# Four graph layers on one core: late tiles of the first aggregation go to GpSimd, and other work changes its place

## What was changed

- Tiles 4 to 7 of the first aggregation are copied by GpSimd (`widen_late`), behind its degree work, in all eight graphs. They have a semaphore of their own, `widened_late`; SP's waits and TensorE's follow it.
- ScalarE makes step tiles up to 24 instead of 20 before it copies the first aggregation's sums. The masks 0 to 2 of the next graph are made between the copies of the projections, mask 3 at the step's end.
- TensorE makes guard products 0 to 2 of the next graph before the second aggregation and product 3 after it, where it made product 0; `groups_of` says the same. Products 4 to 7 stay.
- VectorE runs guards 0 to 3 of the next graph at the step's end, after the splits of layer 3's rows, and before layer 3's output. `largest_si` and the casts stand ahead of these splits. The last layernorm of `older`, its statistics and application, moves from the attention stage behind the minima of head 2, together with both copies of the mask sums. Head 3's minima come before layer 1's output.
- GpSimd's `rstd_of(3)` moves behind `widen_late`, SP's stores behind `turn_older`.

```diff
--- before.py
+++ after.py
@@ -97,9 +97,7 @@
             seq += of(0, ("xT", 0), ("q", 0), ("v", 0))
-        if n < 2:
-            seq += of(n, ("s", 0))
-        seq += of(n, *[("s", t) for t in range(1, 5)])
+        seq += of(n, *[("s", t) for t in range(0 if n < 2 else 4, 5)])
         for t in range(T):
@@ -114,10 +112,9 @@
                 + of(n, ("sj", 0)) + of(n + 1, ("v", 0))
-        seq += of(n - 1, ("out3", 0))
-        if n > 0:
-            seq += of(n + 1, ("s", 0))
-        return seq + of(n - 1, ("out3", 1))
+        early = n > 0
+        seq += of(n + 1, *[("s", t) for t in range(3) if early]) + of(n - 1, ("out3", 0))
+        return seq + of(n + 1, *[("s", t) for t in (3,) if early]) + of(n - 1, ("out3", 1))
@@ -249,6 +246,7 @@
         widened = {n: sem(f"{n}_widened") for n in ("agg1", "agg3")}
+        widened_late = sem("widened_late")
         wide_used = sem("wide_used")
@@ -394,7 +392,7 @@
                 if g.base == 1:
-                    sp.wait_ge(widened["agg1"], T)
+                    sp.wait_ge(widened_late, T // 2)
                 elif g.base > 1:
@@ -407,7 +405,7 @@
                 else:
-                    sp.wait_ge(widened["agg1"], o.count(T, 2 * T))
+                    sp.wait_ge(widened_late, o.count(T // 2, T))
                 for t in range(T):
@@ -419,8 +417,6 @@
                     for h in (2, 3):
-                        if kind == "full" and h == 2 and o.base > 0:
-                            store(o.before())
                         fetch_sj(kind, o, h)
@@ -431,6 +427,8 @@
                         turn_older(kind, o)
+                    if kind == "full" and o.base > 0:
+                        store(o.before())
                     spread_sj(g)
@@ -533,12 +531,16 @@
                         values_of(kind, o, n)
-                    if kind == "full" and n == 1 and (o.base > 0):
-                        rstd_of(3, o.before())
                     if 1 + SPLIT_BY_DVE[kind] <= n < pieces + 1:
...
                         take_off(kind, o, n - 2, 1, 2, middle_made, low_made)
+
+            def widen_late(g):
+                pool.wait_ge(turned, g.count(16 * T, 16 * T))
+                for t in range(T // 2, T):
+                    pool.wait_ge(wide_used, wide_used_by("agg1", g, t))
+                    pool.tensor_copy(wide[:, t % (T // 2), :], adjT[:, t, :]).then_inc(widened_late, 1)
@@ -557,6 +559,9 @@
                     degree_of(g)
+                    widen_late(g)
+                    if kind == "full" and o.base > 0:
+                        rstd_of(3, o.before())
                     for k in range(2):
@@ -699,23 +704,25 @@
                     else:
-                        made = steps_until(20)
-                    widen(g, "agg1", range(4, T))
+                        made = steps_until(24)
                     take_sums("agg1", g, agg1T)
...
                     following = Graph(g.base + 1)
+                    masks = kind == "full" and following.base < NB
                     for name, graph, k in (("x2T", g, 0), ("xT", following, 0), ("wh", g, 0), ("wh", g, 1),
...
                         if graph.base < NB:
-                            take_group(kind, graph if name != "sj" else g, name, k)
+                            take_group(kind, graph, name, k)
+                        if masks and name in ("xT", "q", "v"):
+                            make_maskb(following, [("xT", "q", "v").index(name)])
                 if kind != "first":
...
                 if kind == "full" and g.base < NB - 1:
-                    make_maskb(Graph(g.base + 1), range(0, 4))
+                    make_maskb(Graph(g.base + 1), range(3, 4))
@@ -1034,21 +1041,20 @@
                     cast_q(g)
-                guards(kind, g, range(0, 4))
                 if kind == "first":
+                    guards(kind, g, range(0, 4))
                     make_first_maskb(1)
...
                 else:
+                    if g.base == 1:
+                        guards(kind, g, range(0, 4))
                     guards(kind, g, range(4, 5))
...
                     mins(kind, o, 0, range(0, 2))
-                    if finish:
-                        norm_stats(3, older, x_of(older), 0)
-                        norm_stats(3, older, x_of(older), 1)
                     guards(kind, g, range(7, T))
@@ -1059,9 +1065,6 @@
                     take_part(kind, o, 1, 1)
-                    if finish:
-                        norm_apply(3, older, x_of(older), 0)
-                        norm_apply(3, older, x_of(older), 1)
                     mins(kind, o, 0, range(7, T))
@@ -1070,33 +1073,41 @@
                     mins(kind, o, 1, range(4, T))
-                    sums_of_masks(kind, o, 0)
                 norm_apply(0, g, x_of(g), 1)
...
                 if kind == "full":
-                    mins(kind, o, 2, range(0, 4))
+                    mins(kind, o, 2)
+                    if finish:
+                        norm_stats(3, older, x_of(older), 0)
+                        norm_stats(3, older, x_of(older), 1)
+                    sums_of_masks(kind, o, 0)
                     sums_of_masks(kind, o, 1)
-                    mins(kind, o, 2, range(4, T))
+                    if finish:
+                        norm_apply(3, older, x_of(older), 0)
+                        norm_apply(3, older, x_of(older), 1)
                     combine(kind, o, 0)
+                    mins(kind, o, 3)
                 for k in range(2):
...
                 if kind == "full":
-                    mins(kind, o, 3, range(0, 4))
                     combine(kind, o, 1)
-                    mins(kind, o, 3, range(4, T))
                 norm_apply(1, g, x_of(g), 0)
...
                     end_of_heads(kind, o)
+                largest_si(g)
+                following = Graph(g.base + 1)
+                if following.base < NB:
+                    cast_x(following)
+                    cast_q(following)
+                if kind == "full":
                     split_x3(o, 0)
                     split_x3(o, 1)
-                largest_si(g)
-                if g.base < NB - 1:
-                    cast_x(Graph(g.base + 1))
-                    cast_q(Graph(g.base + 1))
-                if kind == "full":
+                    if following.base < NB:
+                        guards(kind, following, range(0, 3))
+                        guards(kind, following, range(3, 4))
                     layer3_out(kind, o, 0)
@@ -1274,7 +1285,11 @@
                 for c, t in early + late:
-                    if c == 0:
+                    if c == 0 and agg == "agg1" and t >= T // 2:
+                        pe.wait_ge(widened_late, of.count(T // 2, t + 1 - T // 2))
+                    elif c == 0 and agg == "agg1":
+                        pe.wait_ge(widened[agg], of.count(T // 2, t + 1))
+                    elif c == 0:
                         pe.wait_ge(widened[agg], of.count(T, t + 1))
@@ -1309,12 +1324,15 @@
                 o = g.before()
+                if g.base < NB - 1:
+                    for t in range(3):
+                        guard_scores(kind, Graph(g.base + 1), t)
                 pe.wait_ge(split3, o.count(6, 3))
...
                 if g.base < NB - 1:
-                    guard_scores(kind, Graph(g.base + 1), 0)
+                    guard_scores(kind, Graph(g.base + 1), 3)
                 times_weights(o, "agg3", "out3", agg3T, b3_s, 1)
@@ -1330,9 +1348,7 @@
                 else:
-                    if g.base < 2:
-                        guard_scores(kind, g, 0)
-                    for t in range(1, 5):
+                    for t in range(0 if g.base < 2 else 4, 5):
                         guard_scores(kind, g, t)
...
                         scores(kind, g, n)
```

## What the kernel has to compute

```python
# layer 0: attention with one head; scores are exponentiated, all 1024 x 1024
q, k, v = x @ Wq.T + bq, x @ Wk.T, x @ Wv.T + bv
ctx = softmax(q @ k.T / sqrt(128) + (1 - adj) * -10000) @ v
# layer 1: mean over neighbours
agg = (adj / adj.sum(-1)) @ x;  out = leaky(agg @ W.T + b, 0.01)
# layer 2: graph attention with 4 heads of 32
e = leaky(s_i + s_j, 0.2), masked by adj; alpha = softmax over i; out_j = sum_i alpha_ij Wh_i
# layer 3: normalised adjacency with diagonal
d = rsqrt(deg(adj + I));  out = (d * (adj + I) * d) @ x @ B
```

## Baseline

| what | value |
|---|---|
| median of three runs | 1005.48 us (1004.79 to 1006.26) |
| the profiled execution | 1003.88 us |
| its span | 1002.0 us |
| mean granted TensorE clock | 0.937 of full speed |
| TensorE, VectorE, ScalarE, GpSimd busy | 86%, 74%, 59%, 33% |
| a full step | about 118 us |
| the first step, up to the second's scores | about 100 us |

### One profiled run, no edit

The page is one execution under the profiler, slowest core; times in us unless marked ns, Lnnn a source line. Parts: engine busy times, 40 slices in busy tenths (PEclk is TensorE's granted clock), DMA queues, the critical chain, the costliest instruction groups (busy, mean ns, idle before and its releaser), DMA issues.

```text
span 1002.0 us, 25308 instructions
## 1 busy us (share of the span) xinstructions
PE 860.9 (86%) x10852; PEld 689.5 (69%) x10852; DVE 744.5 (74%) x1635; ACT 588.7 (59%) x667; POOL 334.8 (33%) x335
## 2 busy tenths in 40 slices
PE   4985899879999799888998799987998979985774
PEld 3663589747887479855797468964788747973773
DVE  4325775968778695977959788695959779597986
ACT  1672485566764578465764667655685557735432
POOL 2021250416324152243504253240622425134504
PEclk9997899979999999998999999997999999998788
DMA  9701415450356414480174503554044721505100
GB/s 186 114 22 31 97 53 97 86 127 1 85 87 133 80 43 94 66 166 18 43 128 86 128 1 85 87 120 92 17 100 61 165 42 43 106 3 127 43 25 21
DMA packets 166607, 77.91 MB, mean 78 GB/s; under 512 B 136640, under 2 KB 154176, under 8 KB 166496
## 3 DMA queue, kind: packets, MB, share of 16 engines
q1 hardware_dynamic: 157008, 59.00, 28.7%
q0 software_dynamic: 8448, 16.78, 9.4%
q10 hardware_dynamic: 1040, 0.52, 0.2%
HBM read 55.18 MB, written 4.33 MB: 59 GB/s over the span
## 4 chain that ended last, share of the span: by engine, by line
PE 62%; DVE 25%; issue 5%; ACT 4%; POOL 0%; DVEq 0%; POOLq 0%; ACTq 0%
PE ring L1267 12%; PE Z L1282 11%; PE ring L1213 10%; PE ring L1248 9%; PE Z L1235 8%; DVE cmat L825 6%; DVE x L861 3%; PE ring L1211 2%; DVE ring L770 2%; DVE rest L944 2%; PE ring L1176 2%; ACT maskb L608 2%; PE ring L1181 1%; DVE meanvar L854 1%; DVE small L912 1%
## 5 line engine op out<-in xcount | busy, mean ns | idle before, releaser
L660 ACT ACTIVATE steps<-sjrow,steepsi 128x1024 bf16<-128x1024 f32 x248 | 267.3, 1139 | 96.1 <-DVE cmat L825 85.8
L1267 PE MATMUL ring<-vparts,cmat 128*128 128x66 bf16 x4416 | 161.2, 200 | 44.2 <-DVE cmat L825 28.3
L1267 PEld LDWEIGHTS ring<-vparts,cmat 128*128 128x128 f16 x4416 | 154.8, 102 | 50.8 <-DVE cmat L825 32.5
L825 DVE TENSOR_TENSOR cmat<-steps,adj 128x1024 f16<-128x1024 bf16 x180 | 152.0, 893 | 13.0 <-ACT steps L660 11.0
L1213 PE MATMUL ring<-qT,xT 128*128 128x512 f32 x256 | 151.7, 677 | 0.0
L488 POOL TENSOR_SCALAR vareps<-meanvar 128x4 f32<-128x4 f32 x64 | 16.6, 260 | 391.0 <-DVE meanvar L854 391.0
L1235 PEld LDWEIGHTS Z<-vv,probs 128*128 128x128 f32 x1024 | 123.0, 192 | 35.1 <-issue 21.7
L624 ACT ACTIVATE wide<-adjT 128x1024 fp32r<-128x1024 f16 x128 | 124.7, 1045 | 37.5 <-PE Z L1282 37.5
L1235 PE MATMUL Z<-vv,probs 128*128 128x129 f32 x1024 | 125.5, 276 | 13.1 <-ACT probs L667 9.0
L1282 PE MATMUL Z<-wide,parts 128*128 128x512 f32 x512 | 128.1, 402 | 9.6 <-DVE parts L870 5.1
L667 ACT ACTIVATE probs<-ring 128x1024 f32<-128x1024 f32 x64 | 65.3, 1020 | 118.7 <-PE ring L1213 118.7
(11 more groups left out here) (118 smaller groups left out, 1217.4 us busy)
## 6 DMA issues: line engine op xcount, KB each, us to landing
adj<-in_adj_dram POOLq DMA_DIRECT2D x16, 1024.0 KB, 12.8
sjrow<-sj_rows SPq DMA_DIRECT2D x32, 512.0 KB, 4.2
out_dram<-x SPq DMA_DIRECT2D x16, 256.0 KB, 2.4
x<-in_x_dram SPq DMA_DIRECT2D x7, 512.0 KB, 5.5
adjT<-adj SPq DMA_TRANSPOSE x128, 3.4
x<-in_x_dram ACTq DMA_DIRECT2D x1, 512.0 KB, 4.2
small<-in_a_dram SPq DMA_DIRECT2D x1, 128.0 KB, 10.3
sj_rows<-steps SPq DMA_DIRECT2D x8, 16.0 KB
```

The costliest lines, as they stand in the source:

```text
L660: act.activation(steps[:, n % STEPS, :], sjrow[:, h % 2, :], ACT.Relu, bias=steepsi[:, t, h:h + 1], scale=STEEP).then_inc(step_made, 1)
L825: dve.tensor_tensor(c_of[:, t, :], steps[:, n % STEPS, :], adjs[o.parity][:, t, :], ALU.min)\
L1267: last = pe.matmul(s[:, jt, 0:VW], c_of[:, t, jt * P:(jt + 1) * P], vparts[:, t, h, part, :], start=t == 0 and part == 0, stop=t == T - 1 ...
```

## Forecast, written ahead of the run

TensorE's waits, mostly for VectorE, were taken to bound the kernel. Terms -9.0 + 6.3 + 2.1 + 0 - 10.8 + 2.1 = -9.3 us took 1003.88 to 994.6; with 1.6 for the median, 996.2, range 982 to 1012.

## Measured

The kernel now needs 1.2% less time.

The changed kernel takes **993.35 us** (median of four runs, 992.51 to 994.86) against 1005.87 us of the kernel before on the same chip: a ratio of 0.9878, 95% interval 0.9861 to 0.9895. The forecast was 996.2. Its sum was made between profiled executions: there 1003.88 us became 994.86, so -9.0 us where -9.3 was worked out. The spans are 1002.0 and 993.1 us. By the medians the gain is 12.5 us: the profiled execution of the changed kernel is the slowest of its four (mean granted clock 0.943, against 0.947 in the two fastest), and that of the kernel before is faster than all four of its own. So the total is right, though -9.0 is the comparison that flatters it; how far its terms are right, stage by stage, is the subject of the rest.

A forecast was written before the change was run, and what follows sets the result against it.

The forecast's parts named there:

- Older normalisation: Attention: moving it out removes the last context products' 1.51 us wait for an exponential in six steps, -9.0 us.
- Late tiles on GpSimd: First aggregation: 1.2 us a tile on GpSimd, +6.3 us over seven full steps and +2.1 in the first.
- rival 3: First aggregation: GpSimd copies at line rate, 1.0 us a tile; total 989.8 us; chance 0.12.
- rival 1: First aggregation: each GpSimd copy loses a 0.69 us minimum to VectorE, 1.9 us a tile; total 1018.6 us; chance 0.22.
- The formula: First aggregation's length: 1.21 + 4d + 2.62 us, d being GpSimd's time for a tile.
- Step tiles and heads at zero: Heads: four more step tiles and earlier head 3 minima don't move the head projections; 0, between -1 and +1 a step.
- VectorE bound: Heads: all of VectorE's work after 401.25 remains, and the head projections still need its last combination.
- rival 2: First scores: TensorE's shorter idling no longer brings the 1.2 GHz level, 11.4 us more gained; total 984.8; chance 0.18.
- Guards forward: Step end: second aggregation later, scores at 452.1 instead of 454.10; 1.8 us less in six steps, -10.8 us.
- Load and masks: Masks between ScalarE's copies: the adjacency load lands at 429.3, just when the node copy ends; priced zero.
- Rival 4: Masks: the first waits for its load, ScalarE's queue stands 3.4 us in six steps, 20.4; total 1016.6; chance 0.08.
- Step 7: Last full step: the split waits for both head copies, 2.2 us later, priced +2.1 us.

The follow-up runs named there:

- run 2: Changed kernel with the older graph's last layernorm (VectorE's statistics and application, GpSimd's deviations) back in the attention stage: 1007.75 us, ratio 1.0017 to the kernel before.
- run 4: Kernel before with only the late tiles on GpSimd and 24 step tiles ahead of the sums on ScalarE: 1019.78 us, ratio 1.0131.
- run 5: Changed kernel with VectorE's old order in the heads: layer 1's output first, head 3's minima in two halves around head 1's combination: 991.83 us, ratio 0.9852.
- run 6: Changed kernel with head 3's minima between the two halves of layer 1's output: 996.86 us, ratio 0.9906 to the kernel before.
- Run 3: Changed kernel with guard products 1 to 3, four guards, masks 0 to 2 and the order of splits and casts put back: 1013.62 us, ratio 1.0067.
- run 7: Changed kernel with GpSimd issuing the next adjacency's load ahead of layer 1's deviations and the diagonal: 989.84 us, ratio 0.9841 to the kernel before.
- run 11: Changed kernel with 24 unused extra products before the head projections and 30 behind the second aggregation: 980.51 us, ratio 0.9743 to the kernel before.
- run 12: Changed kernel with early adjacency load, the first step's late tiles on ScalarE and both sets of extra products (24 and 30): 982.99 us, ratio 0.9771.

## Review

### Why the prediction was right, and which steps were not

*Older normalisation.* Held, mechanism and price: -1.77 us a step for -1.5, and run 2 puts the stretch back to the hundredth. The term was read from one step's wait.

*Late tiles on GpSimd.* The number held, and that was luck. The slope over two small operations gave 1.21 us a tile, the profile shows 1.23 on average. But only one of the 32 tiles took about that (1.26): the others fall into two kinds, as the times show (ns: least, median and most).

```profile
L543 POOL CAST wide<-adjT x32: 1028/1042/1502, 68.6 to 850.6; 128x1024 fp32r<-128x1024 f16 x32
...
383.84 1.55 DVE L832 TENSOR_TENSOR maskb<-steps,adj 128x1024 f16<-128x1024 bf16 x1 [0.35 <-ACT steps L665]
384.79 1.50 POOL L543 CAST wide<-adjT 128x1024 fp32r<-128x1024 f16 x1
```

A tile with no minimum beside it took 1.03 to 1.04 us, which is rival 3's case; two of the four in each full step from graph 2 on met a minimum and took 1.50, which is rival 1's mechanism. The two minima took 1.55 and 1.52 us for 0.69 alone. So each engine paid: VectorE 1.7 us inside its idle time, GpSimd 0.9 us on the path of the aggregation. This agrees with the rule of the Trainium skill (SBUF — State Buffer, "SBUF: two separate sides"), by which the operation that comes second waits until the other engine's has ended. Rival 1 had counted four collisions of 0.69 us, and two of 0.46 came. In run 4, with more minima beside them, the tiles took 1.38. The formula gave 8.63 us for the aggregation, the stretch takes 8.72; the rest of the difference between +0.9 and +1.15 is on the side of before, whose stretch is 7.57 us between starts and not the 7.73 of the earlier trace rows. In the first step, where VectorE was idle, the four tiles took 3.99 us together, 1.00 each. That is near the rough line rate that the Trainium skill (GPSIMD Engine Reference, section 4.1) gives one-input work, by the prediction's estimate 0.85 us and a start.

```profile
68.58 3.99 POOL L543 CAST wide<-adjT 128x1024 fp32r<-128x1024 f16 x4
69.67 0.73 PE L1297 MATMUL Z<-wide,parts 128*128 128x512 f32 x2 [3.24 <-POOL wide L543]
70.66 5.07 PE L1297 MATMUL Z<-wide,parts 128*128 128x512 f32 x14 [0.26 <-POOL wide L543]
```

Its aggregation took 1.8 us longer (13.02 for 11.23) for the 2.1 forecast, again from other terms: 1.15 by the later start, 0.11 by slower tiles where 0.9 was worked out, and the rest with a granted clock of 0.57 from 70 to 74 us, where it was 1.00 before. Graph 1's first context came 1.1 later.

*Step tiles and heads at zero.* Held: -0.08 a step, and runs 5 and 6 fit the VectorE bound. But the term looked at the start of the projections alone. What the new order does to TensorE ahead of them, a wait of 2.28 to 3.76 us where 0.33 stood, was the thing **missed**: the clock fell behind it in five of six steps and cost 1.56 us a step (run 5). It is in none of the rivals, though rival 2 was a statement on the same clock 25 us later.

*Guards forward.* The working had the second aggregation 1.95 later and the scores 3.75 sooner after it, net -1.8; measured +3.18 and -4.15, and -0.66 for a shorter low clock at the scores. Net -1.63. At full clock, as in run 5, the order alone gives 8.98 - 7.36 = +1.62 and 14.47 - 18.33 = -3.86, net -2.24. The low clock at the projections takes 1.56 back and gives 0.30 (the scores come sooner after a late aggregation), and the clock at the scores gives 0.66, a third of rival 2's price. So a term too small by 0.4 us and two effects of the clock that it did not have cancelled: that the sum came out at -9.0 for -9.3 owes something to luck here too. Run 3's 20 us show that the part's worth hangs on what stands beside it.

*Load and masks.* Rival 4's wait came, which the prediction named as a sign of being wrong, but not its price: the masks waited 14.8 us for loads in all, against 20.4 in the rival, and the second aggregation to the scores still took 14.17 us for the 14.6 worked out. Without it, and with more steps at full clock, run 7 is 3.5 us faster; the two were not told apart.

*Step 7.* +2.4 us up to the second aggregation for +2.1. As said, its split waits for both head copies.

*Rival 2.* Near in its price, wrong in its condition. The shorter wait, 2.99 us, didn't keep the clock up; one filled down to 1.31 did. Run 11 took 1.53 us a step off the changed kernel's stretch and 2.19 off that of before, for the 1.9 named.

### What to carry to other kernels

Price a reordering by what it does to the idle time *ahead of* TensorE's work, too, not only by when that work starts: behind a wait of 2.3 to 3.8 us the next few matmuls took up to twice their time here, in most steps and not in all. Where TensorE waits for a slot anyway, and a bank is free, products whose results nobody reads can be worth more than the reordering itself (here 13 us for two short loops, 11 of them with the second, against 12.5 for the whole change). Of a change with several parts, take each away and run each alone: here the two that were taken away cost 12.4 and 20.3 us, more than the whole gain, since the parts lean on each other. The third was over 1% slower by itself; in the changed kernel only its engine was put back, which made no difference, and not its order.

### What the runs showed of the hardware

- The granted clock behind one and the same wait isn't the same each time. In the changed kernel a wait of 3.74 to 3.76 us was followed by full speed in one step and by half speed in four; in run 11 a wait of 2.40 or 2.41 us behind 24 products was followed by each in three steps. What decides between them wasn't found.
- While a load through GpSimd's queue runs in the heads (212 GB/s in the window from 408 to 412 us of run 12), TensorE stops for 0.85 to 2.40 us without a releaser, 16.5 us in ten places of that run, and 14.2 in ten places of run 7. In the changed kernel, where the load comes later, there is none in the heads. The traces point to the fetch of its instructions: at each of these twenty stops a packet of 16 KB on the instruction queue q8 had landed 1.2 to 1.6 us before TensorE went on. That q8 is TensorE's own fits its count, 85 packets in the changed kernel and 88 in run 12, which has 348 products more. No run varied it, so the cause stays argued.
- GpSimd's conversion of 128x1024 from f16 to fp32r took 1.03 us with no two-input operation of VectorE beside it and 1.50 us when it met one; that one took 1.52 to 1.55 us for 0.69. The mean depends on how many meet: 1.00 a tile in the first step, 1.23 in the full steps, 1.38 in run 4.
